# Two decoder layers on one core: the second layer's attention and projection put between the feed-forward pairs, and attention values projected per live key tile

## The chip, the cores and the metric

One core of a Trainium2 chip runs the whole program. The metric is device microseconds (us) of one launch, the median of the runs; lower is better. TensorE (PE) multiplies matrices, VectorE (DVE) and ScalarE (ACT) read its accumulators and do the elementwise work, GpSimd (POOL) works between tiles in the on-chip memory, and the SP queue issues every DMA. Each engine works through its own list of instructions in order and meets the others only through semaphores.

## What is computed

The input is `x`, 4 batches of 512 tokens by 256 features, and a context of the same shape. Four steps follow one another, each with a residual sum:

```python
x = x + L0_xattn(layernorm(x), ctx, ctx, mask)    # softmax attention, 16 heads of 16
x = x + L0_ffn(layernorm(x))                      # silu(gate) * up, then down; 4-bit inputs and weights
x = x + L1_xattn(layernorm(x), ctx, ctx)          # 4 heads of 64, gated exponential decay, causal
x = x + L1_ffn(layernorm(x))                      # Hadamard turn, 4-bit rounding, ternary weights
```

The mask of the first attention is one row of keys for all queries. The kernel reads at run time which of the four key tiles (128 keys each) hold a live key, and takes a branch for each tile. In the given data one tile of the four is live.

## The kernel before

There is one list, ORDER, of entries (stage, index), and each engine runs its own part of every stage in that order (the loops `for name, i in ORDER` at the end of each engine's block). So a stage that comes earlier in the list stands earlier in the queue of every engine that has a part in it, SP and POOL too. Before, ORDER is built by `plan()` from templates, in three stretches.

**Attention and weights.** A unit w (0 to 7) is half the heads of batch w // 2. `project(w)` makes keys and queries, `split(w)` cuts them in bf16 parts which SP bounces through DRAM. `attend(w)` does, for each live key tile and in the order of the string TILE, row scores of the next unit (r, reduced to maxima by DVE at L1019), column scores of this one (c, exponentials on ACT) and the weighing of the values (v). `mchain` and `maxima` bring the maxima through DRAM to the next unit. `values(b)` projects all four key tiles of a batch at once, in 16 matmuls (each shown as 2 records) on PE through `two_tiles` (L1378) and 2 additions on DVE (L980). `leave`, `turn0`, `out0` end a batch. `wscale`, `wgrid`, `wturn` quantize and turn the three feed-forward weights, `wgrid(3)` the ternary ones, as their loads land in one shared buffer.

**Feed-forward.** A pair p (0 to 7) is two token tiles. `xscale`, `xgrid`, `xturn` quantize its input, `gateup(p, 0..3)` multiplies and gates (PE at L1568, Silu on ACT), `hscale`, `hgrid`, `hturn` quantize the hidden values, `down(p)` (L1589) ends it.

**Last layer**, by batch b. `ln3s`, `ln3a`, `x3turn`, `gates`, `gatelog`, `gaterows`, `gatecols`, `mtops` make the gates. For each head, `decay` makes exponentials on ACT (L858) and masks them on POOL (L634); `scores` multiplies on PE (L1633) and combines on DVE (L1236); `gather` weighs the context (L1644). `centre`, `norm`, `norm2`, `ln4s`, `spread`, `quant4`, `round4`, `turnq`, `last` end the batch. The decay and the combined matrix have two buffers each (`dec`, `cmat`), indexed by `i % 2`; they lie over the feed-forward's buffers, so `decay` waits for the last pairs (`hid_ready`, `q_scaled`).

PE writes to three accumulator banks that ACT reads, three that DVE reads, and two for the attention output. A bank is written again once its reader has counted up.

## Time and profile before

| what | us |
|---|---|
| median of 3 runs (lowest, highest) | 624.63 (624.21, 625.87) |
| the profiled execution, as a run | 628.4 |
| its span, first to last instruction | 626.7 |
| PE, DVE, POOL, ACT busy | 500.3, 391.5, 230.1, 223.7 |

The span falls into the three stretches above: the first `gateup` begins at 233.13 us, the last `down` ends at 416.0 us. A busy time is the union of an engine's instructions. A row of a group gives the line, the engine, the operation, what is written and read, the count, the summed busy time, the mean of one in ns, and the idle time ahead of them with what ended it. The granted clock is TensorE's as a share of 2.4 GHz.

### The profile page before, as it was taken

The page shows a single profiled execution, that of the slowest core. Times are in us where ns is not written, and L with a number is a line of the kernel's source. Part 1 is how long each engine was busy: PE and PEld are TensorE (multiplying, and loading weights), DVE is VectorE, ACT ScalarE, POOL GpSimd, SP SyncE. Part 2 cuts the span into 40 slices and gives each one's busy share as a digit, 9 for nine tenths or more (in the row PEclk, how much of TensorE's full clock was granted, in tenths as well). Part 3 has the DMA queues.
Part 4 walks back from the last instruction along what each step waited for, and adds up shares of the span by engine and source line. Part 5 has one row for each costly group of instructions (what it writes and reads, how often), then busy time and mean ns, then how long its engine had stood idle before and what let it go on. Part 6 is the DMA issues. An engine that isn't in the chain of part 4 may idle for free.

```text
span 626.7 us, 7342 instructions
## 1 busy us (share of the span) xinstructions
PE 500.3 (80%) x2438; PEld 327.5 (52%) x2454; DVE 391.5 (62%) x782; ACT 223.7 (36%) x447; POOL 230.1 (37%) x162
## 2 busy tenths in 40 slices
PE   3564897997887877799898889698896797799753
PEld 2332455455455344466555556466465466468532
DVE  3956688886575778979879555435524745453443
ACT  2301461562441541212222352346645525530231
POOL 3682324223301024663656534611343234343320
PEclk9866998998998898899999979899567759755557
DMA  8888555555443000100000100000101000010010
GB/s 300 202 182 251 89 118 135 109 126 142 94 105 70 5 2 0 33 1 1 1 0 1 25 10 0 1 1 9 26 1 35 1 33 1 0 35 1 1 35 33
DMA packets 29608, 34.65 MB, mean 55 GB/s; under 512 B 11928, under 2 KB 25688, under 8 KB 27992
## 3 DMA queue, kind: packets, MB, share of 16 engines
q1 hardware_dynamic: 29552, 33.92, 21.9%
q8 instruction: 34, 0.56, 0.4%
q14 instruction: 22, 0.18, 0.1%
HBM read 25.32 MB, written 8.59 MB: 54 GB/s over the span
## 4 chain that ended last, share of the span: by engine, by line
PE 45%; DVE 17%; ACT 8%; POOL 6%; issue 4%; DMA 1%; DVEq 0%; ACTq 0%; POOLq 0%
PE dve_bank L1633 6%; PE dve_bank L1589 5%; PE act_bank L1644 5%; PE act_bank L1378 4%; PE act_bank L1568 3%; PE dve_bank L1568 3%; PE dve_bank L1378 3%; PE act_bank L1359 2%; POOL arena L598 2%; POOL arena L600 2%; PE act_bank L1421 2%; DVE arena L1089 2%; ACT arena L833 2%; PE dve_bank L1408 2%; PE dve_bank L1412 2%
## 5 line engine op out<-in xcount | busy, mean ns | idle before, releaser
L591 POOL TENSOR_TENSOR arena<-arena,small 128x1408 f32<-128x1408 f32 (+2 forms) x19 | 40.0, 2106 | 91.8 <-DVE small L1081 91.8
L1019 DVE TENSOR_REDUCE arena<-dve_bank 128x4 f32<-128x512 f32 x64 | 42.5, 689 | 41.9 <-PE dve_bank L1412 41.6
L690 ACT ACTIVATE arena<-act_bank 128x512 f32<-128x512 f32 (+2 forms) x72 | 34.6, 502 | 95.1 <-PE act_bank L1557 45.3
L1236 DVE SCALAR_TENSOR_TENSOR arena<-dve_bank,arena 128x512 f32<-128x512 f32 (+1 forms) x64 | 29.2, 488 | 62.5 <-PE dve_bank L1633 50.9
L1633 PE MATMUL dve_bank<-arena,ctxT 64*128 64x512 f32 (+3 forms) x128 | 58.3, 612 | 9.4 <-DVE arena L1236 9.4
L600 POOL TENSOR_TENSOR arena<-arena,small 128x1408 f32<-128x1408 f32 (+2 forms) x19 | 37.4, 1968 | 60.4 <-DVE arena L1110 40.8
L737 ACT ACTIVATE arena<-act_bank 128x512 f32<-128x512 f32 x64 | 35.4, 598 | 59.1 <-PE act_bank L1421 57.8
L1589 PE MATMUL dve_bank<-wdT,arena 128*128 128x256 f32 x192 | 50.5, 409 | 5.5 <-ACT arena L690 4.7
L1644 PE MATMUL act_bank<-arena 128*128 128x65 f32 x320 | 50.5, 330 | 0.5 <-issue 0.5
L1644 PEld LDWEIGHTS act_bank<-arena 128*128 128x128 f32 x320 | 48.9, 244 | 3.4 <-issue 3.0
L1359 PE MATMUL act_bank<-ident,arena 128*128 128x128 f32 x128 | 24.3, 352 | 32.9 <-ACT arena L833 16.2
L1633 PEld LDWEIGHTS dve_bank<-arena,ctxT 64*128 64x128 f32 x128 | 30.8, 259 | 37.0 <-issue 19.2
L1589 PEld LDWEIGHTS dve_bank<-wdT,arena 128*128 128x128 f32 x192 | 35.2, 196 | 20.3 <-issue 8.3
L1568 PE MATMUL act_bank<-wgT,arena 128*128 128x352 f32 x128 | 44.6, 472 | 0.7 <-ACT arena L690 0.7
L1568 PE MATMUL dve_bank<-wuT,arena 128*128 128x352 f32 x128 | 44.2, 469 | 0.2 <-DVEq L1198 0.2
L1359 PEld LDWEIGHTS act_bank<-ident,arena 128*128 128x128 f32 x128 | 19.6, 182 | 37.3 <-ACT arena L833 17.7
L1412 PE MATMUL dve_bank<-arena 96*128 96x128 bf16 x256 | 30.9, 252 | 6.1 <-issue 6.1
L791 ACT ACTIVATE arena<-act_bank 128x352 f32<-128x352 f32 x32 | 14.9, 465 | 56.2 <-PE act_bank L1568 55.8
L1412 PEld LDWEIGHTS dve_bank<-arena 96*128 96x128 bf16 x256 | 24.5, 116 | 19.2 <-issue 12.4
L598 POOL TENSOR_TENSOR arena<-arena 128x1408 f32<-128x1408 f32 x8 | 25.3, 3169 | 23.7 <-DVE arena L1089 23.7
L1568 PEld LDWEIGHTS dve_bank<-wuT,arena 128*128 128x128 f32 x128 | 24.8, 195 | 14.7 <-issue 1.0
L1408 PE MATMUL dve_bank<-maskb,identb 128*128 128x512 bf16 x64 | 30.4, 475 | 2.4 <-DVEq L1026 2.2
(193 smaller groups left out, 984.1 us busy)
## 6 DMA issues: line engine op xcount, KB each, us to landing
k_parts<-arena SPq DMA_DIRECT2D x8, 384.0 KB, 2.6
q_parts<-arena SPq DMA_DIRECT2D x8, 384.0 KB, 3.3
arena<-k_parts SPq DMA_DIRECT2D x24, 128.0 KB, 3.8
arena<-k_parts SPq DMA_DIRECT2D x8, 384.0 KB, 5.2
arena<-q_parts SPq DMA_DIRECT2D x8, 384.0 KB, 7.3
xres<-in_x SPq DMA_DIRECT2D x4, 512.0 KB, 9.7
ctxT<-in_ctxT SPq DMA_DIRECT2D x4, 512.0 KB, 9.9
arena<-q_parts SPq DMA_DIRECT2D x8, 256.0 KB, 8.1
```

What stands on the lines that cost most here:

```text
L591: pool.tensor_tensor(blocks(xs), blocks(src), bc(recip, nb, BLK), ALU.mult).then_inc(q_scaled, 1)
L598: pool.tensor_tensor(xs, xs, m, ALU.subtract).then_inc(pstep, 1)
L600: pool.tensor_tensor(blocks(dst), blocks(xs), bc(scale, nb, BLK), ALU.mult).then_inc(q_out, 1)
L1019: dve.tensor_reduce(mx[:, kt, t, 4 * g:4 * g + 4], bank()[:, :].rearrange("p (h k) -> p h k", h=4), AX.X, ALU.max).then_inc(dve_read, 1)
L1359: mm = pe.transpose(dst[:, t * P:(t + 1) * P], src[:, t, k * P:(k + 1) * P], ident[:, :])
L1378: mm = pe.matmul(dst[:, t * D:(t + 1) * D], lhsT[:, k, tok:tok + P], rhs[:, k, :], start=(k == 0), stop=(k == KD - 1))
L1408: pe.matmul(dst[:, :].rearrange("p (h k) -> p h k", h=4), identb[:, :], maskb[:, t, kt * P:(kt + 1) * P].unsqueeze(1).to_broadcast([P, 4, P]),
L1412: mm = pe.matmul(dst[:, j * P:(j + 1) * P], qs[w % 3][0:RM, 4 * g + j, t * P:(t + 1) * P], ks[w % 3][0:RM, 4 * g + j, kt * P:(kt + 1) * P] ...
L1568: mm = pe.matmul(dst[:, 0:FC], xqT[p % 2][:, k, t * P:(t + 1) * P], wT[:, k, c * FC:(c + 1) * FC], start=(k == 0), stop=(k == KD - 1))
L1589: mm = pe.matmul(dst[:, t * D:(t + 1) * D], hT[0:m, f, t * P:(t + 1) * P], wdT[0:m, f, :], start=(f == 0), stop=(f == NF - 1))
L1633: pe.matmul(dve_bank()[:, 0:S - kt * P], ctxT[part, u, b * S + kt * P:b * S + (kt + 1) * P], x3T[b % 2][part, u, kt * P:S], start=True, st ...
L1644: mm = pe.matmul(dst[:, t, :], cmat[i % 2][:, kt, (t - kt) * P:(t - kt + 1) * P], vl[b % 2][:, kt, h, :], start=(kt == 0), stop=(kt == t))
```

## The change

ORDER is written out as a flat list of 297 entries. Of the parts that the text comes back to:

```diff
-TILE = "rrrrrcrccrccrcccvv"
+TILE = "rrrxrrcrccrccrcccvv"
...
+    ("xbias", 1), ("krows", 0), ("attend", -1), ("mchain", 0), ("split", 2), ("project", 3), ("wscale", 0),
+    ("maxima", 0), ("ln1s", 2), ("wgrid", 0), ("attend", 0), ("lift", 0), ("split", 3), ("mchain", 1),
...
+    ("mchain", 4), ("maxima", 4), ("wturn", 1), ("split", 6), ("leave", 2), ("lift", 3), ("leave", 3),
+    ("turn0", 1), ("ln2", 0), ("wscale", 2), ("project", 7), ("attend", 4), ("mchain", 5), ("maxima", 5),
...
+    ("attend", 7), ("xbias", 3), ("xscale", 0), ("xgrid", 0), ("xscale", 1), ("xgrid", 1), ("lift", 7),
+    ("leave", 7), ("xscale", 2), ("xturn", 0), ("gateup", (0, 0)), ("gateup", (0, 1)), ("xgrid", 2),
...
+    ("gateup", (2, 3)), ("turn0", 3), ("ln2", 2), ("gateup", (2, 1)), ("gateup", (2, 0)), ("gateup", (2, 2)),
+    ("hturn", 0), ("xturn", 3), ("hscale", 1), ("hgrid", 1), ("gateup", (3, 2)), ("out0", 3),
...
+    ("gateup", (3, 0)), ("gateup", (3, 3)), ("down", 1), ("xturn", 4), ("gateup", (4, 3)), ("ln3s", 0),
+    ("xscale", 5), ("ln3a", 0), ("x3turn", 0), ("hscale", 3), ("xgrid", 5), ("hgrid", 3), ("hturn", 2),
...
+    ("scores", (0, 0)), ("gather", (0, 0)), ("hgrid", 4), ("scores", (0, 1)), ("gather", (0, 1)), ("ln3s", 1),
...
+    ("l1setup", 1), ("xgrid", 7), ("hgrid", 5), ("gatecols", 1), ("spread", 0), ("decay", (1, 0)),
+    ("gateup", (6, 1)), ("decay", (1, 1)), ("quant4", 0), ("down", 4), ("hturn", 5), ("hscale", 6),
...
+    ("last", 0), ("centre", 1), ("norm", 1), ("down", 5), ("ln3s", 2), ("norm2", 1), ("gateup", (7, 0)),
+    ("gateup", (7, 1)), ("gateup", (7, 3)), ("gateup", (7, 2)), ("ln3a", 2), ("x3turn", 2), ("gates", 2),
+    ("hscale", 7), ("ln4s", 1), ("hturn", 6), ("hgrid", 7), ("mtops", 2), ("gatelog", 2), ("down", 6),
+    ("spread", 1), ("hturn", 7), ("gaterows", 2), ("quant4", 1), ("gatecols", 2), ("round4", 1), ("down", 7),
+    ("ln3s", 3), ("decay", (2, 0)), ("decay", (2, 1)), ("decay", (2, 2)), ("decay", (2, 3)), ("scores", (2, 0)),
+    ("ln3a", 3), ("turnq", 1), ("mtops", 3), ("x3turn", 3), ("gates", 3), ("gatelog", 3), ("scores", (2, 1)),
+    ("gaterows", 3), ("gather", (2, 0)), ("gather", (2, 1)), ("gather", (2, 2)), ("last", 1), ("gatecols", 3),
+    ("gather", (2, 3)), ("decay", (3, 0)), ("decay", (3, 1)), ("centre", 2), ("norm", 2), ("decay", (3, 2)),
+    ("decay", (3, 3)), ("scores", (3, 0)), ("norm2", 2), ("scores", (3, 1)), ("gather", (3, 0)),
+    ("gather", (3, 1)), ("gather", (3, 2)), ("gather", (3, 3)), ("ln4s", 2), ("spread", 2), ("centre", 3),
+    ("norm", 3), ("quant4", 2), ("norm2", 3), ("ln4s", 3), ("round4", 2), ("turnq", 2), ("last", 2),
+    ("spread", 3), ("quant4", 3), ("round4", 3), ("turnq", 3), ("last", 3),
```

So the feed-forward begins while the outer parts of batch 3's attention (`turn0`, `out0`) are still to come, batch 0 and batch 1 of the last layer lie between the pairs 4 to 7, the gates of batch 2 between the pairs 6 and 7, and the rest of batch 2 and all of batch 3 follow `down(7)`.

The stage `values` is gone. In each even unit the branch of a live tile projects that tile alone (the x in TILE):

```diff
+            def tile_values(b, kt):
+
+                dst = dve_bank()
+                for k in range(KD):
+                    mm = pe.matmul(dst[:, 0:D], ctxT[:, k, b * S + kt * P:b * S + (kt + 1) * P], wv[:, k, :],
+                                   start=(k == 0), stop=(k == KD - 1))
+                mm.then_inc(dve_full, 1)
...
+                            if what == "x" and brings(w):
+                                dve.tensor_tensor(vx[:, kt, :, 0:DK], bank()[:, 0:D].rearrange("p (h d) -> p h d", h=H0),
+                                                  bvr[:, :].rearrange("p (h d) -> p h d", h=H0),
+                                                  ALU.add).then_inc(dve_read, 1)
```

`scores` takes two heads at once, one on each half of the partitions, their matmuls in turn; `dec` and `cmat` have four buffers each, which hold only the causal part (1280 words of 2048), and `decay` waits for the buffer's user four heads before instead of for the end of the feed-forward:

```diff
+            def scores(bu):
+
+                b, u = bu
                 for kt in range(TB):
-                    pe.matmul(dve_bank()[:, 0:S - kt * P], ctxT[part, u, b * S + kt * P:b * S + (kt + 1) * P],
-                              x3T[b % 2][part, u, kt * P:S], start=True, stop=True).then_inc(dve_full, 1)
+                    for part in (slice(0, DH), slice(DH, P)):
+                        pe.matmul(dve_bank()[:, 0:S - kt * P], ctxT[part, u, b * S + kt * P:b * S + (kt + 1) * P],
+                                  x3T[b % 2][part, u, kt * P:S], start=True, stop=True).then_inc(dve_full, 1)
...
-                if i >= 2:
-                    act.wait_ge(c_ready, i - 1)
-                else:
-                    act.wait_ge(hid_ready, 2 * NT)
-                    act.wait_ge(q_scaled, scaled_no["hscale", NT // 2 - 2 + i])
+                if i >= H1:
+                    act.wait_ge(c_ready, i - H1 + 1)
```

The DVE part of `scores` waits for the decay of both heads. POOL masks the diagonal blocks of a decay in two instructions (three blocks and one) instead of one. The layer norms have four sets of statistics instead of two (`NL`), and several small tensors move into memory that the first layer has left.

## Rows read from the trace of the kernel before

**Rows 1.** The page: span, busy time (share) and instructions, granted clock in 40 slices

```profile
span 626.7 us, 7342 instructions
...
PE 500.3 (80%) x2438; PEld 327.5 (52%) x2454; DVE 391.5 (62%) x782; ACT 223.7 (36%) x447; POOL 230.1 (37%) x162
...
PEclk9866998998998898899999979899567759755557
```

**Rows 2.** Windows by stretch: length, engines' busy time (count), granted clock, DMA share, GB/s

```profile
233.10:416.00 182.90, 156.97 (x627) 103.71 (x627) 127.82 (x204) 51.22 (x115) 92.38 (x48) 0.93 0.03 6
...
416.00:626.70 210.70, 164.50 (x747) 118.22 (x746) 102.43 (x230) 91.05 (x187) 62.26 (x53) 0.68 0.05 16
...
280.00:344.30 64.30, 57.98 (x239) 38.11 (x237) 53.68 (x79) 14.77 (x40) 36.63 (x18) 1.00 0.00 1
...
546.00:582.00 36.00, 34.48 (x122) 26.43 (x121) 16.41 (x38) 8.34 (x20) 13.38 (x9) 0.50 0.05 15
```

**Rows 3.** Groups by form: the reductions of the row scores

```profile
L1019 DVE TENSOR_REDUCE arena<-dve_bank 128x4 f32<-128x512 f32 x64 | 42.5, 689 | 41.9 <-PE dve_bank L1412 41.6
```

**Rows 4.** Timeline of PE, one of the later `values`: start, length, line, tiles, records

```profile
137.36 3.72 PE L1378 MATMUL dve_bank<-wv,ctxT 128*128 128x256 f32 x16
```

**Rows 5.** Timeline of PE, from the last unit's end to the first `gateup`

```profile
221.85 0.20 PE L1483 MATMUL out_bank<-maskb,zerob 128*128 128x1 bf16 x2
...
233.13 1.45 PE L1568 MATMUL act_bank<-wgT,arena 128*128 128x352 f32 x4 [0.69 <-ACT arena L690]
```

**Rows 6.** Timeline of DVE and SP, first units; a DMA issue; the weights' reduction

```profile
56.36 0.69 DVE L1019 TENSOR_REDUCE arena<-dve_bank 128x4 f32<-128x512 f32 x1 [3.67 <-PE dve_bank L1412]
...
88.25 0.56 DVE L1086 TENSOR_SCALAR arena<-arena 128x768 int32<-128x768 int32 x1
...
93.61 0.96 DVE L1110 TENSOR_TENSOR arena<-arena 128x768 f32<-128x768 f32 x1
...
42.76 5.25 SPq L393 DMA_DIRECT2D arena<-in_wg  x2
...
arena<-in_wg SPq DMA_DIRECT2D x1, 640.0 KB, 11.1
...
L1077 DVE TENSOR_REDUCE small<-arena 128x96 f32<-128x1536 f32 x2 | 3.5, 1753 | 0.1
```

**Rows 7.** Timeline of PE, `down` of pairs 2, 4 and 5

```profile
305.43 6.03 PE L1589 MATMUL dve_bank<-wdT,arena 128*128 128x256 f32 x24 [0.69 <-ACT arena L690]
...
344.29 6.03 PE L1589 MATMUL dve_bank<-wdT,arena 128*128 128x256 f32 x24 [0.69 <-ACT arena L690]
...
370.80 4.61 PE L1589 MATMUL dve_bank<-wdT,arena 128*128 128x256 f32 x10 [0.77 <-DVEq L1180]
```

**Rows 8.** Timeline of PE, last layer: one `gather`, one head's `scores`, at either clock

```profile
427.15 2.45 PE L1644 MATMUL act_bank<-arena 128*128 128x65 f32 x20
...
429.52 2.49 PE L1633 MATMUL dve_bank<-arena,ctxT 64*128 64x512 f32 x8
...
442.20 4.63 PE L1633 MATMUL dve_bank<-arena,ctxT 64*128 64x512 f32 x8
...
451.86 4.53 PE L1644 MATMUL act_bank<-arena 128*128 128x65 f32 x20
```

**Rows 9.** Groups by form, table loads and the power on POOL

```profile
L827 ACT ACT_TABLE_LOAD x4 | 5.1, 1283 | 0.1
...
L640 POOL TENSOR_TENSOR nvar<-nvar,nhalf 128x16 f32<-128x16 f32 x4 | 12.5, 3132 | 21.1 <-DVE nvar L1267 21.1
```

**Rows 10.** Timeline: `gates(3)`, one head's combining and exponentials, last `gather` read

```profile
516.18 1.93 PE L1609 MATMUL act_bank<-arena,gw 128*32 128x256 f32 x16 [0.26 <-ACT arena L690]
...
522.93 1.68 DVE L1236 SCALAR_TENSOR_TENSOR arena<-dve_bank,arena 128x512 f32<-128x512 f32 x4 [7.63 <-PE dve_bank L1633]
...
537.68 1.78 ACT L858 ACTIVATE arena<-act_bank,arena 128x512 f32<-128x512 f32 x4
...
582.29 0.39 ACT L872 ACTIVATE arena<-act_bank 128x256 f32<-128x256 f32 x1 [9.10 <-PE act_bank L1644]
```

More of the change, by code:

```diff
@@ L65 @@
 NG = 4
-TILE = "rrrrrcrccrccrcccvv"
+NL = 4
+OFF = (0, 512, 1024, 896)
+TRI = 1280
+TILE = "rrrxrrcrccrccrcccvv"
 RM = NS * DK
-UNIT = (
-    (
-        ("ln1s", "b", 2), ("attend", "w", 0), ("lift", "w", 0), ("mchain", "w", 1), ("ln1a", "b", 2),
-        ("maxima", "w", 1), ("leave", "w", 0), ("wscale", "b", 0), ("project", "w", 3),
-    ),
-    (
[3 rows of a table removed]
-    ),
-)
-PAIR = (
-    ("gateup3", "p", 0), ("gateup0", "p", 0), ("gateup1", "p", 0), ("xgrid", "p", 2), ("hscale", "p", 0),
-    ("xscale", "p", 3), ("hturn", "p", -1), ("hgrid", "p", 0), ("down", "p", -1), ("xturn", "p", 2),
-    ("gateup2", "p", 1),
-)
@@ L109 @@
-FIRST = (
-    ("ln1s", 0), ("ln1a", 0), ("split", 0), ("ln1s", 1), ("xt", 0), ("project", 0), ("masksT", 0),
-    ("values", 0), ("xbias", 0), ("project", 1), ("xt", 1), ("xbias", 1), ("split", 1), ("krows", 0),
-    ("ln1a", 1), ("masks", 0), ("attend", -1), ("project", 2), ("mchain", 0), ("maxima", 0), ("split", 2),
-)
-SECOND = (
-    ("attend", 7), ("lift", 7), ("ln2", 0), ("wturn", 3), ("ln2", 1), ("leave", 7), ("turn0", 3),
-    ("xscale", 0), ("xgrid", 0), ("out0", 3), ("xturn", 0), ("xscale", 1), ("ln2", 2), ("xgrid", 1),
-    ("gateup", (0, 0)), ("gateup", (0, 3)), ("xscale", 2), ("gateup", (0, 1)), ("gateup", (0, 2)),
-    ("xgrid", 2), ("xturn", 1),
-)
@@ L122 @@
-THIRD = {
-    0: (
-        ("ln2", 3), ("l1setup", 0),
-    ),
-    4: (
-        ("ln3s", 0),
-    ),
-    5: (
-        ("mtops", 0), ("ln3a", 0), ("x3turn", 0), ("l1setup", 1), ("gates", 0), ("gaterows", 0),
-        ("gatelog", 0),
-    ),
-    7: (
-        ("gatecols", 0), ("decay", (0, 0)), ("decay", (0, 1)), ("scores", (0, 0)),
-    ),
-    8: (
-        ("gather", (0, 0)),
-    ),
-}
-def plan():
-    order = list(FIRST)
-    ends = {"project": 2 * B, "maxima": 2 * B, "mchain": 2 * B, "split": 2 * B, "wturn": 3, "wscale": 3,
-            "wgrid": 3, "xturn": NT // 2, "gateup": NT // 2, "xscale": NT // 2, "xgrid": NT // 2,
-            "hscale": NT // 2, "hturn": NT // 2, "hgrid": NT // 2, "down": NT // 2, "attend": 2 * B, "leave": 2 * B,
-            "lift": 2 * B}
-    def turn(template, at):
-        for stage, by, off in template:
-            i, part = at[by] + off, None
-            if stage[-1].isdigit() and stage not in ("turn0", "out0", "norm2", "quant4", "round4"):
-                stage, part = stage[:-1], int(stage[-1])
-            entry = (stage, i if part is None else (i, part))
-            if 0 <= i < ends.get(stage, B) and entry not in order:
-                order.append(entry)
-    for w in range(2 * B - 1):
-        turn(UNIT[w % 2], {"w": w, "b": w // 2})
-    order.append(("wgrid", 3))
-    order.extend(SECOND)
-    for p in range(NT // 2 + 1):
-        turn(PAIR, {"p": p})
-        order.extend(THIRD.get(p, ()))
-    for b in range(B - 1):
-        turn(BATCH, {"b": b})
-    order.extend(ENDING)
-    for w in range(2 * B):
-        assert order.index(("attend", w - 1)) < order.index(("mchain", w)) < order.index(("maxima", w))
-    return order
@@ L178, in fused_layers @@
+assert len(set(ORDER)) == len(ORDER)
 def fused_layers(nc, a, out, kscr, qscr, nscr):
```

269 lines of the change are left out of this document (147 added, 122 removed), and 9 rows, old and new, of tables (BATCH, UNIT).

## Prediction

> **What bounds the kernel now.** Read the page first, then windows by stretch, then PE's timeline. PE is the busiest engine, 500.3 of 626.7 us, but its granted clock, eight tenths or more in nearly all slices from the fifth to the 28th, is five to seven tenths in most of the last twelve [rows 1]. The windows say why it has to be read by stretch [rows 2]. In the feed-forward (233.1 to 416.0) PE works 157.0 of 182.9 us at clock 0.93, and in its steady part (280 to 344.3) 58.0 of 64.3 us at clock 1.00 with DVE at 53.7: a stretch full of work. In the last layer (416.0 to 626.7, 210.7 us) PE shows 164.5 us, but at a mean clock of 0.68, which is about 112 us at full clock, and DVE, ACT and POOL stand at 102, 91 and 62. No engine is full there. Its chains through ACT and POOL open gaps, and from 546 to 582 the clock is 0.50, so even the busy part is slow. Filling these gaps with feed-forward is where time can be won. The attention is PE-dense with DVE behind it; only one key tile is live (64 reductions are 8 units of 8 banks of one tile) [rows 3].
>
> **The change, part by part.** I follow the span: where the first gateup begins (G, now 233.1), where the last down ends on PE (T, now 416.0), and the tail behind it (now 210.7).
>
> **Values.** One `values` takes 3.72 us of PE for four key tiles, 0.93 us a tile [rows 4]. For batches 1 to 3 it lies in the dense PE part between units; each becomes one tile in a branch: 3 x (3.72 - 0.93) = 8.4 us less. Batch 0's lay beside start-up waits and now costs 0.93. Net -7.4 us.
>
> **End of the attention.** Unit 7 ends at 222.05, the first gateup starts at 233.13 [rows 5]. Between them stand leave, turn0, out0 (as many matmuls as `values`) and waits for DVE and POOL. The new list lets `xscale(0)` and `xgrid(0)` run on DVE during unit 7, which brings no row scores, and puts turn0 and out0 behind pair 2. Left are leave, xturn and their reads, about 2.5 us: -8.6 at G. Turn0 and out0 (4.6 us of PE) are paid later.
>
> **DVE work put ahead of units.** `wscale(0)`, `ln1s(2)` and `wgrid(0)` now stand before `attend(0)` on DVE, and its reductions wait behind them. wscale needs the weight load, issued at 42.76 and some 11 us on its way [rows 6]; `split(1)` on POOL is moved ahead of `xbias(1)`, so SP reaches that issue about 6 us sooner, and the load lands near 48. From there: wscale 3 (reduction 1.75, three small ones), maxima 0.4, ln1s 2.2, wgrid 6.3 (eight instructions, 88.25 to 94.57) [rows 6], so the reductions begin near 61 instead of 56.4: +4.5, or +9 if the load is not earlier. Further on `wscale(2)` waits on DVE, ahead of unit 4, for a load that SP issues only after `wturn(1)`: I take +4 (0 to +8). `wgrid` beside later units lies under PE work; where it is late, `maxima` and its DMA round trip are late with it. SP's `split(3)` is put ahead of `maxima(1)`, but ends before unit 1 needs it. So G = 233.1 - 7.4 - 8.6 + 4.5 + 4 = 225.6.
>
> **Feed-forward with two batches inside.** A pair takes (344.29 - 305.43) / 2 = 19.4 us [rows 7], of which PE works 90% [rows 2]: 17.5, or 140 for eight pairs. The last layer's 112 us of PE at full clock after 416, and about 8 before it (batch 0's gates and first scores), make 30 a batch. Ahead of T now stand two batches less `last(1)` and `turnq(1)`, and batch 2's gates: 58 us. With turn0 and out0: 140 + 58 + 4.6 = 203 us between G and T, if PE never waited. DVE has about 185 there (53.7 over 3.3 pairs is 16.2 a pair; the 102 behind 416 and some 10 ahead of it are 28 a batch) [rows 2]: a close second.
>
> PE will wait. Walking the list, I find: `x3turn(0)` behind down(1), ln3s, the power and ln3a, with one gateup as cover, 6; batch 0's scores and gathers paced by DVE, with `hgrid(4)` between the two score units, 8; batch 1's scores and `spread(0)`, the latter put ahead of a decay, 10; `gateup(7, ...)` behind centre and norm on DVE, which hold a POOL power of 3.1 [rows 9], 6; `hturn(7)` behind ln4s and hgrid, 4; half clock after such gaps, 3. That is 37 us (15 if the list's filler covers most, 75 if each costs double). The one look that the old trace gives is bad: down(4) to down(5), with batch 0's gates between, took 26.5 us where 19.4 is usual [rows 7]. T = 225.6 + 203 + 37 = 465.6.
>
> **Scores in pairs and four buffers.** At full clock one head's scores take 2.49, at half clock 4.63; a gather 2.45 or 4.53 [rows 8]. DVE combines one head in 1.7 to 1.9 us [rows 10], so a unit of two heads can't leave PE faster than some 3.6, against 5.0 one after the other. No row shows two halves of the partitions at work together; I take 0 before T (bounds -1.4 x 4, and +1 x 4 for DVE waiting on both heads' decay). The Trainium skill's TensorEngine Tiling (Array Packing), Key Properties, says that different tiles can execute in parallel; by it the lower bound would hold, -5.6, and the same again in the tail. Splitting POOL's mask adds about 0.2 us sixteen times, hidden by the exponentials (1.78 a head) [rows 10], else 3 us.
>
> **Table loads.** A load is 1.28 us on ACT [rows 9]. In the list, changes between Silu, Exp and Ln rise from 12 to 19: 9 us more, of which perhaps 3 lie on PE's waits above (bounds 0 and 9); ACT has about 115 of 240 us there. The Trainium skill's ScalarE: Activation LUTs, What ACT_TABLE_LOAD costs, speaks against this part: it gives 2.66 us for a switch, with a drain. By that the seven would be 18.6; the row shows 1.28 as the load's own time.
>
> **Tail.** Behind down(7): its addition and ln3s 3, four decays on ACT 7.1 [rows 10] ahead of `ln3a(3)` 2.1, turn and read 2.2: gates(3) begins 14 us after T. Then gates, gatelog, gaterows (4.5), gatecols, decays, two score units and eight gathers: 45 to 50, part of it at half clock; before, the way from gates(3) at 516.2 to the last gather read took 66 us [rows 10], with half of batch 2 in it. The last gather is read at 582.29 and the span ends at 626.7 [rows 10, 1]: 44; `ln4s(3)` ahead of `round4(2)` takes 1.4 off. Tail: 14 + 47 + 43 = 104 (92 to 116).
>
> **Sum.** 465.6 + 104 = 569.6 span. The profiled run was 628.4, 1.7 over its span and 3.8 over the median, so 569.6 + 1.7 - 3.8 = 567.5 us: 57 faster.
>
> **Rivals.**
> *The filler covers nearly all.* Waits 15 instead of 37, tail 97: 567.5 - 22 - 7 = 538. For it: four buffers, and PE and DVE both have room. Against it: both are over 75% full between G and T, in order, with the same three banks.
> *Waits cost double.* Each chain of the last layer stands in front of a gateup on DVE or ACT, and the feed-forward waits with it: 75 instead of 37: 605. For it: the 26.5 us pair. Against it: gateups and downs of other pairs lie between most steps.
> *The clock falls in the mixed stretch: slower.* Now the 140 us of feed-forward run at the 2.4 GHz level (clock 1.00) and the last layer partly at 1.2 GHz (0.50) behind gaps of several us. If the gaps that come with the last layer pull the mixed stretch down, PE's 203 us grow by the share at half clock. The gain at T and in the tail is 57 us, so it decides from 57 / 203 = 28% of this work at half clock. At 40% it is 567.5 + 81 = 649. Against it: gaps I find are 4 to 8 us with 20 us of matmul between them, and the slices from 344 to 416, where batch 0's gates and first scores already stood, show 9, 7, 9, 8, 9, 9 [rows 1].
> *Attention gives nothing.* Late DVE work holds units 0, 4 and 6 and eats the 7.4 and 8.6: G stays at 233 and the time is 575.
>
> **How the numbers follow.** Chances: forecast, with attention giving nothing inside it, 0.66; filler covers nearly all 0.20; double waits 0.09; clock 0.05. The bounds of G (-4, +8), waits (-22, +38) and tail (-12, +12) don't add up at once. Down to 538 and up to 598 leaves out the lower half of the second case, most of the third and the fourth: 0.2. A measurement of this kernel tells about 0.3% (2 us) from no change. Slower by more than that needs the clock case past its point: 0.04; within it 0.01; faster 0.95.
>
> **What would show it.** Right: first gateup near 225; down(7) ending near 465; clock over 0.85 between them; the last `gather` read about 43 us before the end; 19 table loads. The values step is wrong if four L1378 groups on wv stay; the DVE step if unit 0's reductions begin by 57; the waits if PE's idle time between G and T is far from 37; the pairing if a score unit takes 5 us at full clock (no concurrency) or under 4. The prediction as a whole is wrong if the tail stays over 130, since then batch 3's chain, not the filling, sets the end.

## The result: 1.1% faster instead of 9%

The changed kernel takes 619.4 us (median of six runs, 617.2 to 621.8) against 625.8 for the kernel before, run beside it; the ratio is 0.989, with a 95% interval of 0.985 to 0.993. The direction was forecast, the size was not: 6 us instead of 57. The profiled execution took 617.2 us.

The profile after, first its page (the lines of [rows 1]):

```profile
span 615.4 us, 7255 instructions
...
PE 481.4 (78%) x2406; PEld 321.2 (52%) x2406; DVE 387.9 (63%) x778; ACT 231.2 (38%) x454; POOL 231.3 (38%) x178
...
PEclk9778697897979899999989965989759895955656
```

Then windows of it, in the columns of [rows 2]: up to the first `gateup` (G), from there to the end of the last `down` (T), the tail, a stretch of feed-forward without last layer, and the two stretches between G and T that hold the gathers of batches 0 and 1:

```profile
0.00:247.60 247.60, 171.22 (x1010) 96.88 (x1010) 158.28 (x342) 80.08 (x144) 74.71 (x62) 0.86 0.50 122
247.60:504.80 257.20, 229.82 (x1025) 164.49 (x1026) 177.34 (x320) 107.93 (x221) 126.48 (x85) 0.88 0.05 11
504.80:615.40 110.60, 80.35 (x372) 59.84 (x371) 52.32 (x116) 43.23 (x90) 30.14 (x32) 0.64 0.04 15
247.60:311.00 63.40, 60.10 (x240) 40.58 (x240) 51.44 (x89) 15.41 (x35) 29.38 (x17) 1.00 0.00 1
360.00:380.00 20.00, 20.00 (x79) 17.04 (x76) 10.80 (x29) 3.42 (x10) 9.15 (x6) 0.50 0.00 1
440.00:460.00 20.00, 20.00 (x97) 19.25 (x97) 6.65 (x10) 2.81 (x9) 5.93 (x3) 0.50 0.07 15
```

The forecast put G at 225.6, 240 us from G to T and 104 behind T. Measured are 247.6 (+22.0), 257.2 (+17.2) and 110.6 (+6.6): the 45.8 us that are missing. Each part has its own cause, and the runs below take them one by one. From the profile of each run, and its median:

| kernel | median us | ratio to before, 95% | G | G to T | behind T |
|---|---|---|---|---|---|
| before | 625.8 | | 233.1 | 182.9 | 210.7 |
| changed | 619.4 | 0.985 to 0.993 | 247.6 | 257.2 | 110.6 |
| e1_old_front | 603.8 | 0.954 to 0.970 | 233.1 | 260.9 | 110.7 |
| e2_old_rest | 657.9 | 1.041 to 1.058 | 262.3 | 186.3 | 207.4 |
| s1_static | 591.2 | 0.937 to 0.950 | 229.1 | 249.7 | 110.9 |
| s2_delay | 638.0 | 1.015 to 1.029 | 267.3 | 251.7 | 110.6 |
| b1_defer | 598.4 | 0.942 to 0.958 | 229.4 | 257.1 | 110.7 |
| b2_quiet | 605.3 | 0.957 to 0.971 | 231.9 | 255.0 | 110.8 |
| s3_start | 617.3 | 0.978 to 0.993 | 247.5 | 257.0 | 110.7 |
| c1_relax | 620.1 | 0.981 to 0.995 | 249.6 | 257.4 | 110.7 |
| c2_relax_start | 611.4 | 0.962 to 0.979 | 246.3 | 257.6 | 110.7 |
| s4_end | 600.3 | 0.942 to 0.958 | 231.7 | 258.9 | 110.6 |
| e4_dense | 616.2 | 0.975 to 0.992 | 250.0 | 250.2 | 113.7 |
| e3_mix | 625.9 (614 to 632) | | 248.1 | 266.7 | 111.1 |
| c4_dense2 | 587.4 | 0.924 to 0.939 | 227.9 | 250.8 | 110.7 |
| c3_work | 615.5 | 0.973 to 0.987 | 228.7 | 277.1 | 111.2 |
| b3_quiet_dense | 605.9 | 0.958 to 0.973 | 233.2 | 255.5 | 113.8 |
| b4_single | 618.8 | 0.979 to 0.993 | 248.2 | 250.7 | 117.0 |
| d1_late_turns | 593.6 | 0.941 to 0.952 | 226.0 | 254.9 | 110.6 |
| d2_one | 585.3 | 0.931 to 0.940 | 224.1 | 246.7 | 110.8 |

Each profile is of one execution, and those of e3_mix, s4_end, c2_relax_start and c4_dense2 are over 1.5% above the fastest run of their kernel, which counts as slow here and is left out of the ratios, though not out of the medians.

### The profile page after: what moved, and what is told of

Its sections match the earlier page's. It is cut to its first block, busy times and chain, and to the rows that moved or that the text cites. A ratio compares the mean times of both kernels' runs of the same rounds, so it can differ in the third digit from the quotient of the medians.

```text
span 615.4 us, 7255 instructions
## 1 busy us (share of the span) xinstructions
PE 481.4 (78%) x2406; PEld 321.2 (52%) x2406; DVE 387.9 (63%) x778; ACT 231.2 (38%) x454; POOL 231.3 (38%) x178
## 4 chain that ended last, share of the span: by engine, by line
PE 40%; DVE 9%; ACT 6%; issue 3%; POOL 3%; DVEq 0%; ACTq 0%; POOLq 0%
PE act_bank L1620 10%; PE dve_bank L1566 7%; PE dve_bank L1609 5%; PE act_bank L1545 4%; PE dve_bank L1545 3%; PE act_bank L1345 3%; PE act_bank L1326 2%; PE act_bank L1586 2%; ACT arena L661 1%; PE dve_bank L1345 1%; PE act_bank L1556 1%; ACT maskTb L806 1%; DVE arena L1122 1%; DVE arena L1055 1%; DVE small L1043 1%
## 5 line engine op out<-in xcount | busy, mean ns | idle before, releaser
L1620 PE MATMUL act_bank<-arena 128*128 128x65 f32 x320 | 59.7, 374 | 0.5 <-issue 0.5
L1620 PEld LDWEIGHTS act_bank<-arena 128*128 128x128 f32 x320 | 58.6, 288 | 1.4 <-issue 1.1
L1545 PE MATMUL act_bank<-wgT,arena 128*128 128x352 f32 x128 | 46.8, 491 | 2.2 <-ACT arena L661 2.2
L661 ACT ACTIVATE arena<-act_bank 128x512 f32<-128x512 f32 (+2 forms) x64 | 29.5, 488 | 46.1 <-PE act_bank L1326 20.4
L1609 PE MATMUL dve_bank<-arena,ctxT 64*128 64x384 f32 (+3 forms) x128 | 41.5, 623 | 3.8 <-DVE arena L1202 3.8
L1202 DVE SCALAR_TENSOR_TENSOR arena<-dve_bank,arena 128x512 f32<-128x512 f32 (+3 forms) x64 | 28.3, 487 | 18.3 <-PE dve_bank L1609 15.1
L1326 PE MATMUL act_bank<-ident,arena 128*128 128x128 f32 x96 | 16.3, 326 | 27.6 <-DVE arena L927 17.4
L1378 PE MATMUL dve_bank<-maskb,identb 128*128 128x512 bf16 x64 | 31.9, 499 | 5.8 <-DVEq L992 5.8
L1382 PEld LDWEIGHTS dve_bank<-arena 96*128 96x128 bf16 x256 | 25.5, 121 | 19.7 <-issue 13.6
L1609 PEld LDWEIGHTS dve_bank<-arena,ctxT 64*128 64x128 f32 x128 | 23.1, 243 | 22.8 <-DVE arena L1202 14.8
L1545 PEld LDWEIGHTS act_bank<-wgT,arena 128*128 128x128 f32 x128 | 24.7, 202 | 15.6 <-ACT arena L661 3.3
```

Of the source, the lines that this page charges most:

```text
L661: act.activation(dst, src, ACT.Copy).then_inc(act_read, 1)
L1326: mm = pe.transpose(dst[:, t * P:(t + 1) * P], src[:, t, k * P:(k + 1) * P], ident[:, :])
L1378: pe.matmul(dst[:, :].rearrange("p (h k) -> p h k", h=4), identb[:, :], maskb[:, t, kt * P:(kt + 1) * P].unsqueeze(1).to_broadcast([P, 4, P]),
L1382: mm = pe.matmul(dst[:, j * P:(j + 1) * P], qs[w % 3][0:RM, 4 * g + j, t * P:(t + 1) * P], ks[w % 3][0:RM, 4 * g + j, kt * P:(kt + 1) * P] ...
L1545: mm = pe.matmul(dst[:, 0:FC], xqT[p % 2][:, k, t * P:(t + 1) * P], wT[:, k, c * FC:(c + 1) * FC], start=(k == 0), stop=(k == KD - 1))
L1609: pe.matmul(dve_bank()[:, 0:S - kt * P], ctxT[part, u, b * S + kt * P:b * S + (kt + 1) * P], x3T[b % 2][part, u, kt * P:S], start=True, st ...
```

## Experiments on the two halves of the list

OLD is the list of the kernel before without `values` (its scores in pairs), NEW the flat list.

```diff
+FRONT = OLD[:OLD.index(("gateup", (0, 0)))]
+ORDER = FRONT + [e for e in NEW if e not in FRONT]
```

> The changed kernel with one part undone: up to the first gateup the list goes in the order of the kernel before (the values stay inside the tile's branch), behind it in the new order. Theory: the new order of the attention costs the 22 us by which the first gateup came later than forecast (247.6 instead of 225.6), because DVE and POOL work was put ahead of the units and the reads of the split parts now fall on the entries of the branches. Then the first gateup begins near 228 and the time is about 600. Rival: the values inside the branch, with their longer branch, cost it, whatever the order. Then the first gateup stays at 244 to 248 and the time at 616 to 620.

```diff
+FRONT = NEW[:NEW.index(("gateup", (0, 0)))]
+ORDER = FRONT + [e for e in OLD if e not in FRONT]
```

> The other part undone: the new order up to the first gateup, and behind it the order of the kernel before, with the scores in pairs and the four buffers kept (a pair stands where its heads' decays allow). From the first gateup to the end took 393.6 us before and 367.8 after. Theory: the 26 us come from feed-forward work standing between the steps of the last layer; then the time is about 640 to 647. Rival: they come from the scores in pairs and the four buffers; then it stays at 619 to 628.

e1: 603.8, near the theory's 600: the new order of the attention costs 15.6 of the 22 us that the rest wins. G is 233.1, not 228: more below. e2: 657.9, above the theory's 640 to 647. G rises to 262.3, because the old rest puts `turn0(3)` and `out0(3)` ahead of the first `gateup` again, which the expectation forgot; behind G it takes 393.7 us, as before the change (393.6), although scores go in pairs and four buffers are there. So the 26 us won behind G come from feed-forward between the steps of the last layer.

## Experiments on the attention

In the changed kernel PE stands still at the entry of units 1 to 4, between two dead tiles (here unit 1; L1412 is the placeholder of a dead tile):

```profile
88.65 0.22 PE L1412 MATMUL out_bank<-zerob 128*128 128x1 bf16 x3
94.42 0.53 PE L1412 MATMUL out_bank<-zerob 128*128 128x1 bf16 x6 [5.55 <-issue]
```

The others are 4.47, 5.91 and 3.72 us; before the change the four were 2.28, 2.82, none and 2.95. The DMA view of this gap (queue and kind: packets, MB, share) shows one packet of the instruction queue, which brings program code, and a weight load beside it:

```profile
q1 hardware_dynamic: 135, 0.44, 41.6%
q8 instruction: 1, 0.02, 1.6%
...
arena<-in_wu SPq DMA_DIRECT2D x1, 640.0 KB, 4.2
```

Two runs test it, one without jumps and one with the same jumps and other transfers beside them:

```diff
-                    with pe.If(n["flag"][kt] == 1):
+                    if kt == 3:
```

> The changed kernel with the branches taken out: the live tile of the given mask is written into the program, so PE, DVE and ACT run the same matmuls, reductions and counts, but none of them jumps. (It leaves out the choice of tiles at run time.) In the changed kernel PE stands still between the dead tiles for 5.55, 4.47, 5.91 and 3.72 us at the entry of units 1 to 4, with nothing but issue named, and runs at half clock behind it; before the change it was 2 to 3 us or nothing. Theory: the jump costs these gaps. Then they are gone, the first gateup begins at 213 to 222 instead of 247.6 and the time is 585 to 597. Rival: PE waits there for something else (a load, DVE); then the gaps stay and the time is 612 to 620.

```diff
                 if w >= 3:
                     sp.wait_ge(o_done, w - 2)
+                    sp.wait_ge(act_full, act_banks["attend", w - 2] - 8)
...
                     sp.wait_ge(wT_ready, 4)
+                    sp.wait_ge(act_full, act_banks["attend", 1] - 8)
...
                     sp.wait_ge(wT_ready, 8)
+                    sp.wait_ge(act_full, act_banks["attend", 4] - 8)
```

> The changed kernel with one kind of transfer moved: SP issues the reads of the split parts, and the loads of the second and third weight, only when the running unit has passed its three dead tiles (a wait for a count that PE gives there). Theory: the gaps at the entry of units 1 to 4 are longer than before because these transfers, which the new order starts just then, share the DMA engines with the fetch of the jump's target; then the gaps fall to 2 to 3 us each, the first gateup begins at 234 to 240 and the time is 606 to 612. Rival: the longer branch code alone makes them; then they stay at 4 to 6 us and the time is 617 to 624, with the loads that come later.

s1: 591.2, with G at 229.1, as the theory had it for the time; G fell less (18.5), since PE then waits 11.85 us for DVE in unit 0 and 3.3 to 4.3 us for the maxima in three later units. Page line of the instruction queue in s1 (34 packets and 0.56 MB in the changed kernel):

```profile
q8 instruction: 19, 0.31, 0.2%
```

s2: 638.0, far slower, yet its timeline has no gap between dead tiles in units 1 to 4. The loss is another wait, which neither theory nor rival named: SP's queue is in order, and the maxima stood behind the delayed reads.

```profile
89.42 0.43 PE L1415 MATMUL out_bank<-zerob 128*128 128x1 bf16 x9
...
103.92 0.61 PE L1393 MATMUL act_bank<-maskTb,identb 128*128 128x512 bf16 x1 [11.09 <-DMA arena<-max_parts]
```

So the reads were put behind the maxima (the second weight's load keeps its wait; left out of the cut):

```diff
+            late = {w: ORDER.index(("maxima", w - 2)) > ORDER.index(("split", w)) for w in range(3, 2 * B)}
...
             def maxima(w):
...
+                if late.get(w + 2):
+                    read_parts(w + 2)
```

> The changed kernel with the delay of s2_delay, mended: the reads of the split parts of units 3 to 5 are issued by SP behind the transfer of the maxima that the running unit waits for, not ahead of it (units 6 and 7 as in s2_delay); of the weights only the second is delayed. In s2_delay PE's gaps between dead tiles in units 1 to 4 were gone, but PE waited 11.09, 9.56 and 10.06 us for the maxima, which stood behind the delayed reads in SP's queue. Theory: the gaps come from transfers that meet the jump, and the loss of s2_delay from SP's order alone; then neither is left, the first gateup begins at 228 to 238 and the time is 598 to 610. Rival: delayed reads come too late for the next unit, wherever SP issues them; then the first gateup stays at 245 or later and the time at 617 or more.

b1: 598.4, 21 us under the changed kernel, with nothing changed but when SP issues. G is 229.4, from G to T it takes the same 257.1. The four gaps are 0.48, none, 0.42 and 2.74 us, 16 less of the 18 by which G fell. The entry of unit 1 now:

```profile
90.24 0.22 PE L1423 MATMUL out_bank<-zerob 128*128 128x1 bf16 x3
90.94 0.52 PE L1423 MATMUL out_bank<-zerob 128*128 128x1 bf16 x6 [0.48 <-issue]
```

PE's program is the same in both, and so are its matmuls ahead of the gap. The packet of the instruction queue is not at the same place: in the changed kernel it falls between 91.4 and 93.1 us, 2.5 us into the gap, in b1 between 86 and 90, ahead of it (first line changed, second b1):

```profile
q8 instruction: 1, 0.02, 5.5%
...
q8 instruction: 1, 0.02, 1.6%
```

Without the jump no gap (s1), with it 5.55 us beside transfers and 0.48 with the transfers moved: the transfers that the new list starts at the entry of a unit are shown to be the cause, by holding up that packet. Whether the reads or the weight's load weigh more was not separated. Quiet DMA engines do not always mean a short gap: the 2.74 us of b1's unit 4 and the 2.28 us of unit 1 before the change have next to no transfers in them. The Trainium skill (Advanced Engine Details and Errata, Control Flow Timing) gives about 108 ns for a compare and branch; the gaps at these jumps are up to 5.9 us, so that instruction alone does not make them. The same page (ISA Cache) states cache lines of 16 KB; the packets agree with that size (0.56 MB in 34).

The same delay in the old order:

```diff
+                    sp.wait_ge(dve_full, dve_banks["attend", -1] - 8)
                     load_batch(2)
```

> The order of s4_end (profile: first gateup at 231.7, gaps between dead tiles 24 us in all up to there) with the same delay of the reads, and with the loads of the third and fourth batch and of the first weight issued when unit -1 has passed its dead tiles. Theory of the transfers that meet the jump: most of the 24 us go; the first gateup begins at 214 to 222 and the time is 582 to 593. Rival: in this order the reads meet the jumps seldom, and the later loads hold up the weights; then the first gateup stays at 229 to 233 and the time at 597 to 604.

b2 (order of s4_end, delay as in b1): 605.3, about the rival (597 to 604), with G at 231.9 as the rival had it. Its gaps stay at 1.5 to 2.9 us, about what a jump cost with quiet engines above, and, in unit 0, at 5.94. The DMA view shows other transfers beside them: writes of the split parts, and in unit 0 the loads, which the new wait put just there. These were not moved in a run.

**The start and the weights.** DVE's timeline in the changed kernel: the first instruction of `wscale(0)`, the last of `wgrid(0)`, and unit 0's first reduction (answers to [rows 6]):

```profile
54.58 1.75 DVE L1043 TENSOR_REDUCE small<-arena 128x96 f32<-128x1536 f32 x1
...
65.89 0.96 DVE L1076 TENSOR_TENSOR arena<-arena 128x768 f32<-128x768 f32 x1
...
67.88 0.69 DVE L980 TENSOR_REDUCE arena<-dve_bank 128x4 f32<-128x512 f32 x1 [1.03 <-PE dve_bank L1382]
```

```diff
+FRONT = OLD[:OLD.index(("split", 2)) + 1]
+ORDER = FRONT + [e for e in NEW if e not in FRONT]
```

> The changed kernel with the order of the kernel before up to split(2), the start, and the new order behind it (wscale(0) and wgrid(0) still stand ahead of unit 0 on DVE). In the changed kernel the flags of the mask are ready at 39.2 instead of 32.6 us, with DVE's instructions on the mask stretched to three times their time while POOL adds xbias and sets ones. Theory: these 6.6 us go through to the first gateup; then it begins at 240 to 242 and the time is 611 to 614. Rival: unit 0 waits for wscale, wgrid and their load all the same; then the first gateup stays at 246 to 248 and the time at 617 to 621.

```diff
-    ("wscale", 0), ("maxima", 0), ("ln1s", 2), ("wgrid", 0), ("attend", 0),
+    ("maxima", 0), ("ln1s", 2), ("attend", 0),
...
+    ("leave", 0), ("wscale", 0),
...
+    ("mchain", 2), ("wgrid", 0), ("leave", 1), ("wturn", 0),
...
+    ("mchain", 3), ("wscale", 1),
```

> b1_defer (598 us, first gateup at 229.4) with the quantizing of the first two weights put back behind the units: wscale(0) behind leave(0), wgrid(0) behind mchain(2), and the steps that hang on them (wturn, wscale(1), wgrid(1), wscale(2)) later by as much. Theory: DVE's weight work ahead of unit 0, which begins only when the load has landed (54.3 in s3_start), holds unit 0's reductions from about 57 to 67.9 and that reaches the first gateup. Then they begin at 57 to 60, the first gateup at 218 to 223 and the time is 586 to 592. Rival: the same DVE work then stands ahead of a later unit; then the first gateup stays at 227 to 233 and the time at 595 to 603.

> c1_relax with the start (up to split(2)) in the order of the kernel before, which in s3_start made the flags ready 6 to 7 us sooner and nothing else sooner. Theory: with the weight work out of the way the sooner start now reaches unit 0 and the first gateup: 4 to 7 us less than c1_relax. Rival: unit 0 waits for its split parts, whose transfers share the DMA engines with the loads, so the time is that of c1_relax within 2 us.

s3: 617.3 and G at 247.5, the rival: DVE stands 4.90 us for the weight's load, which lands at 54.3, no sooner than in the changed kernel. c1: 620.1, the rival too, and worse than its 595 to 603. (c1 and c2 also drop b1's wait ahead of the second weight's load.) Unit 0's reductions begin at 63.1 instead of 67.9, but PE then waits 8.58 us for `wturn(0)` and twice 4.9 in `leave`: DVE's weight work is only held elsewhere. c2 has G 3.3 us sooner than c1 and a time 9 us lower (605 to 616), beyond the 4 to 7 of its theory; unit 0's reductions begin at 57.9. So the late start and the weights hold unit 0 side by side: by these runs the sooner start counts only when the weights do not stand in front of unit 0.

**The end of the attention.** In the changed kernel (answer to [rows 5]):

```profile
244.46 0.20 PE L1460 MATMUL out_bank<-maskb,zerob 128*128 128x1 bf16 x2
...
247.61 1.45 PE L1545 MATMUL act_bank<-wgT,arena 128*128 128x352 f32 x4 [0.69 <-ACT arena L661]
```

```diff
+    ("attend", 7), ("ln2", 0), ("ln2", 1), ("wturn", 3), ("xscale", 0), ("xgrid", 0), ("xscale", 1),
+    ("xgrid", 1), ("lift", 7), ("leave", 7), ("xscale", 2), ("xturn", 0),
```

> The old order of the attention (as in e1_old_front) with the end of the attention as in the changed kernel: xscale and xgrid of the first two pairs run during unit 7, and turn0 and out0 of the last batch stand behind pair 2. With the old end the first gateup began 11.1 us after the start of the last lift, with the new one 2.9 us. Theory: the step is worth what the prediction gave it, 8.6 us at the first gateup (to about 225) less 4.6 us of matmuls paid later, so the time is 598 to 601. Rival: PE waits longer in the feed-forward for what now comes later, and the time stays at 602 to 606.

s4: 600.3 (591.9 to 605.9); 3.5 us under e1 and 1.2% under its ratio, but the runs of the two overlap (e1: 601.9 to 606.4), so a gain is not settled. The median lies in the theory's 598 to 601, but not by its mechanism, at least in the profiled execution: G fell by 1.4, not 8.6: what was taken out came back as a wait for `xgrid(0)` on POOL, since in the old order ln2 and the ternary weight stand in front of it.

```profile
223.42 1.15 PE L1476 MATMUL dve_bank<-ident,arena 128*128 128x128 f32 x8 [0.96 <-ACT arena L724]
229.89 1.12 PE L1534 MATMUL act_bank<-ident,arena 128*128 128x128 f32 x4 [5.32 <-POOL arena L567]
```

## Experiments on the clock, the pairs and the waits

The windows above show the 1.2 GHz level (0.50) from 360 to 380 and from 440 to 460, where PE has no idle time at all; it works on pairs of scores and on gathers there. In the feed-forward alone it stands at the 2.4 GHz level (1.00). A gather took 2.45 us at full clock before [rows 8]; here three in a row take 13.06, with waits of no more than 0.49 us just ahead:

```profile
353.51 2.38 PE L1609 MATMUL dve_bank<-arena,ctxT 64*128 64x384 f32 x10 [0.21 <-DVE arena L1202]
356.38 2.96 PE L1620 MATMUL act_bank<-arena 128*128 128x65 f32 x20 [0.49 <-issue]
359.26 6.35 PE L1609 MATMUL dve_bank<-arena,ctxT 64*128 64x512 f32 x16
365.54 13.06 PE L1620 MATMUL act_bank<-arena 128*128 128x65 f32 x60
```

So other work was put between them, first useless, then useful:

```diff
+                for j in range(2):
+                    pe.matmul(po[0][:, :], ident[:, :], wgT[:, j, 0:512], start=True, stop=True)
                 pe.wait_ge(c_ready, i + 1)
```

> The changed kernel with two matmuls added ahead of each of the 16 gathers, 128x128 by 512 columns, into a bank that is no longer used; nobody reads them. By the gateup's 336 ns for 352 columns at full clock they are 0.49 us each, 15.6 us in all, pure loss unless the clock answers. Theory (narrow work lets the clock fall): the gathers of all batches, 59.7 us now, go to near 2.45 each, 40 us, and the score units beside them gain too, so the time is 600 to 615 although work was added. Rival (the clock doesn't depend on the kind of work): the gathers stay at 4.2 each where they are so now and the time is 635 to 650.

```diff
-    ("gather", (0, 0)), ("hgrid", 4), ("scores", (0, 1)), ("gather", (0, 1)),
+    ("gather", (0, 0)), ("gateup", (5, 2)), ("hgrid", 4), ("scores", (0, 1)), ("gather", (0, 1)), ("gateup", (5, 0)),
...
+    ("gather", (1, 0)), ("gateup", (7, 0)), ("gather", (1, 1)), ("down", 5),
```

> The changed kernel with three gateups of pair 5, two of pair 7 and down(5) moved between the gathers of batches 0 and 1; nothing else. In the profile of the changed kernel the granted clock is 0.50 from 360 to 380 and from 440 to 460, where PE has no idle time but does only pairs of scores (64 rows) and gathers (65 columns). Theory: it is this kind of work in one piece that the clock falls behind, so with dense work between them the stretches stay at or near 1.00, gathers take near 2.5 us instead of 4.2, and the time falls by 8 to 15 us, to 604 to 611. Rival: the clock falls behind the waits ahead of these stretches or the gathers wait on DVE; then the stretches stay at 0.50 and the time at 617 to 625.

e4: 616.2, though the added work is twice what the expectation said (two matmuls take 1.98 us in the rows below, as each is shown as two records; 29 us in all; c4's 7.8 and b3's 15.6 are as much too low). Windows, then PE's timeline:

```profile
250.00:500.20 250.20, 223.04 (x1057) 152.25 (x1058) 177.10 (x320) 107.87 (x221) 126.49 (x85) 0.97 0.05 11
500.20:613.90 113.70, 82.72 (x404) 56.20 (x403) 52.16 (x116) 43.23 (x90) 30.14 (x32) 0.77 0.04 14
360.00:380.00 20.00, 19.78 (x114) 14.39 (x113) 12.79 (x31) 3.87 (x12) 9.18 (x6) 1.00 0.00 1
```

```profile
366.58 1.98 PE L1617 MATMUL out_bank<-wgT,ident 128*128 128x512 f32 x4
368.40 2.34 PE L1622 MATMUL act_bank<-arena 128*128 128x65 f32 x20
```

A gather is 2.34 us again, and the window from 360 to 380 has clock 1.00. PE's idle time from G to T is the same (27.2 us, 27.4 in the changed kernel), and so are its three longest waits. So it is the kind of work, not a wait ahead of it, that the clock fell behind. e3 stays open as a time (its runs lie from 614 to 632); its profile has 1.00 from 440 to 460, but 0.59 from 360 to 380, where PE now has 3.1 us of idle time, and a new wait of 10.05 us for `x3turn(2)`, whose cover, `gateup(7, ...)`, had been moved away.

Both again on b1, where only batches 0 and 1 get such work:

```diff
-                for j in range(2):
+                for j in range(2 if b < 2 else 0):
```

> b1_defer with the two added matmuls ahead of each gather of batches 0 and 1 only (7.8 us of added work at full clock; in e4_dense the ones in the tail cost 3 us). Theory: as in e4_dense the stretch from first gateup to last down becomes 250 instead of 257.1 us, and the time is 590 to 594. Rival (the clock's gain was a matter of chance in e4_dense): 257 to 265 and 598 to 606.

```diff
+    ("gather", (0, 0)), ("down", 3), ("scores", (0, 1)), ("gather", (0, 1)), ("gateup", (4, 1)),
...
+    ("gather", (0, 2)), ("hscale", 4), ("ln3s", 1),
...
+    ("gather", (1, 0)), ("down", 5), ("gather", (1, 1)), ("gateup", (6, 1)), ("hscale", 6),
```

> b1_defer with real dense work between the gathers of batches 0 and 1: down(3) and gateup(4,1) among those of batch 0, down(5) and gateup(6,1) among those of batch 1, with hscale and hgrid of pairs 4 and 6 behind them; no chain of the last layer is moved. Theory: the gathers of these batches then run at full clock, from first gateup to last down it takes 247 to 251 instead of 257.1 us, and the time is 588 to 593. Rival: only the records get shorter and PE waits instead; then it stays at 255 or more and the time at 596 to 605.

> b2_quiet with the two added matmuls ahead of each gather of e4_dense. There they took the clock between first gateup and last down from 0.88 to 0.97 and cost 15.6 us of work at full clock; the time fell by 3 us. Theory (the clock's gain and the gain of the attention add up): 2 to 6 us less than b2_quiet. Rival (the gain of e4_dense was chance, as different runs of a kernel lie up to 1% apart): 3 us less to 12 us more than b2_quiet, by the added work.

c4: 587.4, below the expected 590 to 594, and 250.8 from G to T, as expected. c3: 615.5, the rival and worse than its 596 to 605: here useful work costs more than useless, because it has followers. With `hscale(4)` moved back on DVE, `centre(0)` on ACT waits, and the Silu of the next gateups behind it (ACT, then PE):

```profile
378.44 1.06 ACT L860 ACTIVATE maskTb<-arena 128x1024 f32<-128x1024 f32 x1 [14.78 <-DVE arena L1228]
```

```profile
380.04 1.09 PE L1545 MATMUL act_bank<-ident,arena 128*128 128x128 f32 x4 [11.78 <-ACTq L677]
```

b3: 605.9 against 605.3, no gain: with the added work in all four batches, what it costs and what it gives back are equal here (255.5 from G to T, 255.0 in b2; 2.9 more behind T).

**Pairs.** Only the order of the eight matmuls is changed, on PE and DVE:

```diff
-                for kt in range(TB):
-                    for part in (slice(0, DH), slice(DH, P)):
+                for part in (slice(0, DH), slice(DH, P)):
+                    for kt in range(TB):
```

> The changed kernel with one thing undone: the eight matmuls of a score unit go one head after the other (first all of one half of the partitions, then all of the other) instead of alternating, and DVE combines in the same order. Step of the prediction: no gain from the pairs. Then the scores' matmuls stay near the 41.5 us that they take in all in the changed kernel, and the time at 617 to 622. Rival (the two halves of the partitions work at once, as the records that overlap suggest: 16 records of the second unit of batch 0 take 6.35 us at half clock where two heads took 9.2 before): then the scores take 55 to 60 us in all, and the time rises by 3 to 8 us to 622 to 627.

Groups of the score matmuls, in the changed kernel and in b4:

```profile
L1609 PE MATMUL dve_bank<-arena,ctxT 64*128 64x384 f32 (+3 forms) x128 | 41.5, 623 | 3.8 <-DVE arena L1202 3.8
```

```profile
L1609 PE MATMUL dve_bank<-arena,ctxT 64*128 64x128 f32 (+3 forms) x128 | 55.1, 607 | 0.6 <-DVE arena L1202 0.6
```

618.8 us: the pairs save 13.6 us of PE and no time. Behind T b4 is 6.4 us longer, but from G to T 6.5 us shorter, where its clock is 0.92 instead of 0.88 with the same idle time; its gathers take 52.8 us in all instead of 59.7. So the pairs lose in the clock what they gain. The Trainium skill (TensorEngine Tiling (Array Packing), Key Properties) says that different tiles can run in parallel; the groups agree (41.5 against 55.1 us).

**Waits.** The three longest of PE between G and T in the changed kernel, for `x3turn(0)`, `hturn(4)` and `spread(0)`:

```profile
320.46 1.75 PE L1326 MATMUL act_bank<-ident,arena 128*128 128x128 f32 x7 [6.57 <-ACT arena L806]
...
399.36 0.90 PE L1556 MATMUL act_bank<-ident,arena 128*128 128x128 f32 x3 [4.22 <-ACT arena L661]
...
412.95 1.97 PE L1326 MATMUL act_bank<-ident,maskTb 128*128 128x128 f32 x8 [4.05 <-ACT maskTb L806]
```

```diff
-    ("x3turn", 0), ("hscale", 3), ("xgrid", 5), ("hgrid", 3), ("hturn", 2), ("gateup", (4, 0)), ("gates", 0),
+    ("hscale", 3), ("xgrid", 5), ("hgrid", 3), ("hturn", 2), ("gateup", (4, 0)), ("x3turn", 0), ("gates", 0),
...
-    ("spread", 0), ("decay", (1, 0)), ("gateup", (6, 1)),
+    ("decay", (1, 0)), ("gateup", (6, 1)), ("spread", 0),
```

> c4_dense2 (587 us) with two entries moved one or a few places back: x3turn(0) behind gateup(4,0), and spread(0) behind decay(1,0) and gateup(6,1), so that matmuls stand ahead of the two longest waits of PE in that stretch (6.57 and 4.05 us for ln3a and ln4s on ACT). Theory: PE is the path there, so what the moved work covers is won: 4 to 7 us, 580 to 584. Rival: the work is only moved, another wait (gates(0), quant4(0) on DVE) takes their place, and the time stays at 586 to 590.

> d1_late_turns with one added matmul ahead of each gather of batches 0 and 1 instead of two. Theory: half as much dense work already holds the clock, so the time is 2 to 4 us less than d1_late_turns. Rival: the gathers' stretches fall back to half clock and it is 3 to 7 us more.

d1: 593.6, no gain, rather 6 us more than c4: `hturn(2)`, now first, waits 1.70 and 4.04 us in place of `x3turn(0)`, and `spread(0)` waits 5.19 where it now stands.

```profile
294.05 1.20 PE L1567 MATMUL act_bank<-ident,arena 128*128 128x128 f32 x9 [1.70 <-POOL arena L578]
299.30 0.90 PE L1567 MATMUL act_bank<-ident,arena 128*128 128x128 f32 x3 [4.04 <-ACT arena L672]
...
394.75 1.97 PE L1337 MATMUL act_bank<-ident,maskTb 128*128 128x128 f32 x8 [5.19 <-ACT maskTb L817]
```

d2: 585.3, 8 us less than d1 (its theory: 2 to 4), the lowest median of all, though its runs overlap c4's, and 6.5% under the kernel before: one added matmul per gather holds the clock from G to T at 0.96, two at 0.95 in d1 and 0.97 in c4. The gathers take 45.4 us in all with one as with two.

## Why the prediction was wrong, step by step

The largest miss is the clock of the work from G to T: half clock was taken at 3 us and cost 21. Next is a term that the sum had at nothing, transfers that meet the jumps: 11.6 us at G.

**Values: right in work, wrong in place.** PE's work up to G fell by 7.8 us (171.0 in e1 against 178.8 before), as forecast. But up to G e1 differs from the kernel before by little else, and its last unit ends at the same 222 us. Those matmuls had covered waits. Behind `values` [rows 4] PE had no wait before:

```profile
141.16 3.69 PE L1378 MATMUL dve_bank<-wo,arena 128*128 128x256 f32 x16
144.69 1.86 PE L1523 MATMUL act_bank<-ident,arena 128*128 128x128 f32 x12
```

In the same place PE in e1 now waits for ACT and POOL:

```profile
139.58 3.72 PE L1345 MATMUL dve_bank<-wo,arena 128*128 128x256 f32 x16 [1.36 <-ACT arena L661]
144.38 1.92 PE L1500 MATMUL act_bank<-ident,arena 128*128 128x128 f32 x12 [1.07 <-POOL arena L567]
...
153.08 2.02 PE L1353 MATMUL dve_bank<-wv,ctxT 128*128 128x256 f32 x4
```

and one tile's projection, at half clock behind the jump, takes 2.02 instead of 0.93: 3.5 us lost here against 2.8 saved. The step called this stretch dense and looked for no wait behind it: 7.4 us. (A `values` is 8 matmuls, 16 records, not the 16 matmuls that the description of the kernel has; its 3.72 us stand.)

**End of the attention: right.** From unit 7's end to G it is 2.95 us (11.1 before), 8.1 less against 8.6.

**DVE work ahead of units: the wrong end of the bound.** Unit 0's reductions begin at 67.9, 11.5 us later; the forecast took 4.5 and named 9 for a load that is not earlier. The load was not earlier: issued 3 us sooner instead of 6, it took 13.3 to 13.8 us instead of 11.1, and DVE begins on it at 54.58. The step also priced no late start: the flags of the mask are ready 6.6 us later, and unit 0's reductions come back to 57.9 only when weights and start are both moved (c2; s3 alone 67.6, c1 alone 63.1). For `wscale(2)` it took 4, and DVE has no wait there.

**Not in it at all: transfers that meet the jumps.** Units 1 to 4 lose 19.7 us at entry against 8.1 before, 11.6 more. The sum at G: 7.4 + 7.0 + 11.6 - 4.0 + 0.5 = 22.5 of 22.0. It is added up from traces; that the 7.0 of unit 0 reach G is not shown by a run, since c1 and s3 did not win them. The prediction followed every DMA that a queue issues, but asked only who waits for it, not what else passes through the DMA engines.

**G to T: the clock's rival was half true.** PE's idle time is 27.4 us, not 37: x3turn(0) 6.57 (forecast 6), spread(0) 4.05, one hturn 4.22 (4), but scores wait 0.7 for DVE (8) and `gateup(7, ...)` not at all (6). In d1 two of them, given work as cover, were replaced or stayed. The work takes 229.8 us of PE instead of 203, at clock 0.88. With c4's clock of 0.97 it is 223.7, of which eight pairs of added matmuls are 14.6 (1.82 each, from one start to the next): 209. So the work was 6 us too low and half clock costs 21, where the forecast had 3; the other waits were 7 too high (27 instead of 34). The clock rival had 0.05 and was to fall from waits; it came from the gathers and scores, which the old trace already showed at half clock [rows 8] and the sum took at full clock. A clock of 0.88 is 24% of the stretch at 0.50, 62 us; that is at most 31 us of full-clock work, 15% of the 209, short of the 28% from which the change loses. (The six digits that this rival read as 344 to 416 us reach to 439.)

**Pairs: 0 was right by luck.** Two halves of the partitions do work together, and from G to T the pairs cost 6.5 us (b4), outside the bounds of -5.6 and +4; the same amount came back in the tail.

**Tail: near.** 13.5 us from T to gates(3) (14), 53 to the last gather's end (47; four gathers at half clock, 17.3 us), 44 from there (43). The 19 table loads are there, each 1.283 us. The Trainium skill (ScalarE: Activation LUTs, What ACT_TABLE_LOAD costs) has 2.66 for a switch, 1.283 of it for the load as here; no run took the loads away.

## What to carry to other kernels

Matmuls that stand ahead of a wait may be worth nothing when removed: before pricing removed work, look at what is late next in that place. In a kernel with branches, look at which transfers run when an engine jumps: here moving them away was worth 21 us (b1), and putting them ahead of small urgent ones in the same queue cost 19 (s2). Price work at the clock that it has in the trace: the gathers stood at half clock in the old one already.
